# Two attention layers on 8 cores: the product of the weights and V cut from two 64-column products into four of 32 columns

**Trace summary.** One profiled execution on the slowest core, in us unless ns is written; L12 is line 12 of the kernel. 1 busy time (PEld: TensorE's weight loads), 2 busy tenths in 40 slices (PEclk: granted clock), 3 DMA queues, 4 the chain that ended last, 5 costly groups with the idle time before them and its releaser, 6 DMA issues. The chain is left out here.

```text
span 2183.1 us, 44283 instructions; the slowest of 8 cores (2167.0 to 2183.1 us)
## 1 busy us (share of the span) xinstructions
PE 1991.5 (91%) x13472; PEld 846.4 (39%) x13472; DVE 1775.5 (81%) x2435; ACT 1491.5 (68%) x1858; POOL 936.0 (43%) x742
## 2 busy tenths in 40 slices
PE   4999999999996799889999999998974999999998
PEld 2444444444432344333333333322432444454544
DVE  4479999998886788479888999981666999999996
ACT  4488888888895456479999999998553444444443
POOL 0086666665661343123232232321323555555553
PEclk9999999999999999999999999998997999999999
DMA  8512202220352333133345443323875010111000
GB/s 177 159 11 53 31 24 53 43 38 17 58 59 66 89 86 90 63 74 95 96 107 129 124 126 98 107 78 59 251 224 119 21 39 25 35 40 40 30 21 30
DMA packets 120611, 168.33 MB, mean 77 GB/s; under 512 B 71824, under 2 KB 75920, under 8 KB 120256
## 3 DMA queue, kind: packets, MB, share of 16 engines
q1 hardware_dynamic: 76576, 137.18, 21.5%
q0 software_dynamic: 37472, 16.78, 6.8%
q10 hardware_dynamic: 6336, 11.54, 2.0%
HBM read 130.74 MB, written 43.65 MB: 80 GB/s over the span
## 5 line engine op out<-in xcount | busy, mean ns | idle before, releaser
L840 ACT ACTIVATE a_ebf<-a_psS 128x1024 bf16<-128x1024 f32 x512 | 503.0, 1026 | 29.5 <-PE a_psS L925 12.2
L935 PE MATMUL a_pA<-a_ebf,c_v_all 128*64 128x512 bf16 x1024 | 397.5, 388 | 0.3 <-ACT a_ebf L840 0.3
L936 PE MATMUL a_pA<-a_ebf,c_v_all 128*64 128x512 bf16 x1024 | 397.7, 388 | 0.0
L940 PE MATMUL a_pB<-a_ebf,c_ones 128*64 128x512 bf16 x1024 | 390.4, 381 | 4.4 <-DVE a_lsum L681 3.7
L941 PE MATMUL a_pB<-a_ebf,c_ones 128*64 128x512 bf16 x1024 | 390.7, 382 | 0.0
L713 DVE TENSOR_TENSOR a_msk<-a_psS,a_emask 128x1024 f32<-128x1024 f32 x256 | 311.4, 1216 | 77.0 <-PE a_psS L925 44.2
L294 POOL TENSOR_TENSOR p_wqb<-p_q,p_scale 128x1024 bf16<-128x1024 bf16 (+1 forms) x76 | 152.8, 2026 | 420.7 <-DVE p_q L285 420.7
L924 PE MATMUL a_psS<-a_qb,a_kb 64*128 64x512 bf16 x768 | 296.4, 386 | 38.3 <-ACT a_ebf L840 22.7
L881 PE MATMUL a_pj<-c_u_fm,c_wqk 128*64 128x512 bf16 x960 | 319.4, 390 | 12.2 <-DVE a_kb L694 8.0
L883 PE MATMUL a_pj<-c_u_fm,c_wqk 128*64 128x512 bf16 x960 | 319.8, 390 | 0.0
L837 ACT ACTIVATE a_ebf<-a_psS 128x1024 bf16<-128x1024 f32 x256 | 261.9, 1023 | 66.7 <-PE a_psS L919 65.6
(11 more groups left out here) (172 smaller groups left out, 4090.8 us busy)
## 6 DMA issues: line engine op xcount, KB each, us to landing
xs<-r_xt SPq DMA_DIRECT2D x30, 512.0 KB, 4.2
r_xt<-xs SPq DMA_DIRECT2D x30, 512.0 KB, 5.4
p_wch<-f_wd SPq DMA_DIRECT2D x32, 352.0 KB, 4.1
p_wch<-f_wg SPq DMA_DIRECT2D x22, 512.0 KB, 5.2
p_wch<-f_wu SPq DMA_DIRECT2D x22, 512.0 KB, 4.5
r_xt<-x SPq DMA_DIRECT2D x16, 512.0 KB, 5.5
y<-r_xt SPq DMA_DIRECT2D x16, 512.0 KB, 2.6
a_emask<-a_gtab SPq DMA_DIRECT2D x16, 480.0 KB, 7.6
```

What stands on the lines that cost most here:

```text
L840: s.activation(out=ebf[g % NE][:], in_=psS[g % 2][:], func=AF.Exp, scale=np.float32(0.125)).then_inc(ex, 1)
L935: pe.matmul(pA[b % 2][0:64, :], v_all[:, vb:vb + 64], e[:, 0:512], start=first, stop=last, tile_position=(0, 0))
L936: pe.matmul(pA[b % 2][64:128, :], v_all[:, vb + 64:vb + 128], e[:, 512:1024], start=first, stop=last, tile_position=(0, 64))
L940: pe.matmul(pB[0:64, :], ones[:, 0:64], e[:, 0:512], start=first, stop=last, tile_position=(0, 0))
```

**Timings so far.**

- time before, median of 2 (least, most): 2181.41 us (2180.43, 2182.4)
- the profiled execution: its own time, its span: 2184.62 us, 2183.1 us
- spans of the 8 cores: 2167.0 to 2183.1 us
- busy share of the span: TensorE, VectorE, ScalarE, GpSimd: 91%, 81%, 68%, 43%
- first and last product of the weighted values: 121.0 us, 1520.8 us

**Computes.**

```python
# layer 0 (mask from two decays per head), layer 1 (no mask)
q, k, v = proj(Wq, bq), proj(Wk, bk), proj(Wv, bv)      # heads of 64
scores  = einsum('bhqd,bhkd->bhqk', q, k) / 8            # layer 0: * decay_mask
probs   = softmax(scores, axis=-1)
out     = einsum('bhqk,bhkd->bhqd', probs, v)
...
out     = out @ Wo.T + bo
```

**Change tried.** The weighted values of a step are four products of 32 columns each. The first two read the first half of `ebf`, the last two the second half, and the four write the same 128 rows of `pA` as before. Sums, projections and scores stay as they are.

```diff
-            pe.matmul(pA[b % 2][0:64, :], v_all[:, vb:vb + 64], e[:, 0:512], start=first, stop=last, tile_position=(0, 0))
-            pe.matmul(pA[b % 2][64:128, :], v_all[:, vb + 64:vb + 128], e[:, 512:1024], start=first, stop=last,
-                      tile_position=(0, 64))
+            for j in range(4):
+                pe.matmul(pA[b % 2][j * 32:(j + 1) * 32, :], v_all[:, vb + j * 32:vb + (j + 1) * 32],
+                          e[:, j // 2 * 512:(j // 2 + 1) * 512], start=first, stop=last, tile_position=(0, j * 32))
```

**Outcome.** Run time went up by 7.6%.

The kernel with four 32-column products took 2344.84 us (median of 12), the kernel before beside it 2182.22 us (median of 10). The ratio is 1.0758, with a 95% interval of 1.0718 to 1.0797: 163 us slower. The mean granted clock of TensorE is 0.978 on the core shown, against 0.976 before, so the clock is no part of the loss.

A forecast was written before the change was run, and what follows sets the result against it. The prediction took TensorE to set the pace in both attentions. To 2181 us it added 156 us for new layout changes and took off 10 us of slack, giving 2327 us; it predicted 2330 us, range 2265 to 2420 us.

The forecast's parts named there:

- TensorE sets the pace, so its cost shows almost whole: Both attentions: TensorE busy 145.87 of 150 us (layer 0) and 336.84 of 350 us (layer 1), so its gains show almost whole.
- Four 32-column products run side by side as two 64-column ones do: Weighted values in each step: the columns streamed don't change, with 0.22 us for 512 columns as before.
- The rival that they run in part one after another: Weighted values: a second 0.22 us in 1024 steps, 225 us by itself, about 2550 us with the changes; no separate chance given.
- 32 and 64 columns are two layouts, although both leave the rows undivided: Weighted values beside 64-column products: assumed to cost like halves of columns to rows; if one layout, time stays 2181 us.
- The number of new changes, 1728: Attention steps: 1024 from weighted values to sums, plus 368 on the way in in layer 0 and 336 in layer 1.
- 0.09 us for each change: TensorE's layout changes: 0.31 or 0.32 us between starts, some 0.09 us above same-layout products; 156 us for all 1728.
- About 10 us of slack: Attentions: TensorE waited for ScalarE 10.4 us in 350 us of layer 1, so about 10 us of loss is hidden.
- the forecast's 146 us (156 less 10): All 1024 attention steps: 156 us for 1728 layout changes, less about 10 us of TensorE's slack.

**Why the prediction was right.**

The main cause is that TensorE pays about 0.1 us each time the column width of its products changes, and the new 32-column products add 1733 such changes: 64-column sums follow them in each of 1024 steps, and in 709 they also come right behind 64-column products. With sums, projections and the four-product scores put to 32 columns as well, so that no layout change is new, the kernel took 2189.04 us against 2184.08 us before, though it has 7168 more products. With the change alone it took 2344.84 us. More products and loads by themselves cost nothing that can be measured: with the weighted values cut into four 64-column products of 256 elements, as many products as after the change, it took 2186.33 us.

- **TensorE sets the pace, so its cost shows almost whole.** Right in the main. It was busy 145.87 of 150 us in layer 0 before and 149.70 of 150 us after. ScalarE, 325.38 of 350 us in layer 1 before, fell to 284.26 of 350 us, and its waits for scores there grew from 12.2 to 89.2 us.
- **Four 32-column products run side by side as two 64-column ones do.** Right. In the kernel with sums, projections and four-product scores cut to 32 columns too, the sums start 0.21 us after the weighted values, which is the width of one product of 512 elements. The rival that they run in part one after another, about 2550 us, didn't come.
- **32 and 64 columns are two layouts, although both leave the rows undivided.** Right. Sums start 0.33 us after the weighted values in place of 0.22 us, and the weighted values 0.34 us after a projection in place of 0.24 us. The Trainium skill, "TensorEngine Tiling (Array Packing)", Tiling Modes, lists 128x64 and 128x32 as two configurations and says of a change of mode that it "drains the TensorE". The trace agrees in that such a change costs time, 0.10 to 0.11 us; that this time is a drain isn't shown by it.
- **The number of new changes, 1728.** Right but for the steps at the ends: followed through the whole order there are 1733. The loss follows that number: with sums put to 32 columns too there are 957, and that kernel took 2268.46 and 2272.74 us, 86.5 us above before, 0.090 us for each change. The changed kernel lost 162.6 us, 0.094 us for each.
- **0.09 us for each change.** Too small as a cost on TensorE. Over stretches with 980 of the 1024 steps its busy time grew by 179.5 us; these steps hold some 1655 of the changes, so 0.108 us for each. The forecast took the distance between two starts on either side of a change less that of the plain pair. It left out that the first products behind a change take 0.02 us more before whatever follows: the step from sums to two-product scores, a change before and after, went from 0.31 to 0.33 us, and the one from sums to four-product scores, no change in either kernel, from 0.22 us (460.67 to 460.89) to 0.24 us (500.39 to 500.63).
- **About 10 us of slack.** Too small as well. TensorE's idle time in the same stretches fell by 26.5 us (22.02 to 8.21 and 30.91 to 18.26). Its waits for ScalarE and VectorE there, those for exponentials, masks, copies of q and k and copies of the sums, went from 35.9 to 20.0 us; for the rest of the fall the trace names no engine. Only TensorE's waits for the exponentials had been counted, over 350 us of one layer.

The last two were off in opposite directions: 179.5 less 26.5 is 153.0 us for 980 steps, where the forecast's 146 us (156 less 10) stood for all 1024. The stretches ahead of them and between the layers, which hold the other 44 steps, bring 12.6 us more, and the phases behind the attentions give 3.3 us back; the rest to the 162.9 us between the two profiled spans is the rounding of the stretches to whole us. So the forecast of 2330 us, only 15 us under the measured time, rests in part on the luck of two misses that cancel.

What stays open is what the 0.1 us is made of. Behind a change the weight load begins together with its product, while in one layout it begins 0.21 us ahead of it. A load lasts 0.11 us, about as long as the loss, but whether the product waits for its load or both wait for the array to run empty is not told apart by any run here. A kernel that changes layout with no load behind it wasn't tried.

**What to carry to other kernels.**

Count the changes of tile shape on TensorE in the order of issue, not the products: with 512 elements a product, each change cost about as much as half a group of products (0.1 against 0.21 us). If a narrower tile is wanted for one product, give its neighbours the same shape, or put equal shapes side by side. A split that adds products and loads but no change of shape is nearly free as long as the loads stay hidden under the products.

**What the runs showed of the hardware.**

- Four products of 128 rows by 32 columns and 512 elements start 0.21 us before the next four, as two of 64 columns do (0.22 us). The rows show them side by side; a kernel made of them nearly throughout lost 0.18%.
- A change from 64 to 32 columns costs as much as one from halves of the columns to halves of the rows: 0.33 and 0.34 us from start to start against 0.31 and 0.32 us in the kernel before. That the rows stay undivided makes it no cheaper.
- Splitting the weighted values into products of 256 elements, with as many weight loads again, moved the time by no measurable amount (ratio 1.0007), though loads were busy 955.7 us in place of 846.4 us.
